# Multi-head attention stages: head outputs turned one step later, values and next tokens in other PSUM banks, ScalarE and VectorE in other orders

**Trace summary.** How to read it: one execution, slowest core, us unless ns; L and a number is a source line. 1 busy time by engine, 2 the same in 40 slices (tenths; PEclk the granted TensorE clock), 3 DMA queues, 4 the chain that set the end, 5 groups by cost and what they waited for, 6 DMA issues and landing times. The chain is left out here.

```text
span 1937.9 us, 34883 instructions
## 1 busy us (share of the span) xinstructions
PE 1737.8 (90%) x11889; PEld 1414.0 (73%) x11889; DVE 1059.4 (55%) x2932; ACT 959.2 (49%) x2488; POOL 281.9 (15%) x248
## 2 busy tenths in 40 slices
PE   4999999848999999699985899999999489999997
PEld 3777778737888888569975677777776377888885
DVE  5666666544422321124434778888786366666654
ACT  3656555625222222122324777777776156655653
POOL 3111112021312211000001001110111411111100
PEclk9999999978999999899995999999998699999999
DMA  6545555433110110313226333434332355555552
GB/s 205 160 144 163 162 166 166 131 115 130 44 66 12 53 44 1 114 38 127 97 79 173 93 95 103 111 77 97 93 89 45 132 183 159 163 167 153 163 148 82
DMA packets 129183, 220.20 MB, mean 114 GB/s; under 512 B 12397, under 2 KB 47690, under 8 KB 129098
## 3 DMA queue, kind: packets, MB, share of 16 engines
q1 hardware_dynamic: 129098, 219.09, 37.7%
HBM read 153.96 MB, written 65.08 MB: 113 GB/s over the span
## 5 line engine op out<-in xcount | busy, mean ns | idle before, releaser
L505 ACT ACTIVATE l_Pb<-ps,l_negmax 128x256 f32<-128x256 f32 x512 | 235.6, 473 | 204.8 <-DVE l_negmax L630 204.8
L607 DVE COPY l_PTb<-ps 128x512 f32<-128x512 f32 x256 | 176.3, 689 | 274.1 <-PE ps L843 273.8
L843 PEld LDWEIGHTS ps<-ident,l_Pb 128*128 128x128 f32 x2048 | 223.1, 142 | 104.5 <-issue 90.6
L843 PE MATMUL ps<-ident,l_Pb 128*128 128x128 f32 x2048 | 283.3, 282 | 1.3 <-ACT l_PTb L490 1.3
L502 ACT ACTIVATE l_Pb<-l_Pb,l_negmax 128x256 f32<-128x256 f32 x512 | 218.5, 497 | 94.3 <-DVE l_negmax L625 93.8
L793 PE MATMUL ps<-l_xT,l_wq 128*128 128x256 f32 x1152 | 216.3, 309 | 20.1 <-DVE l_E L682 6.1
L793 PEld LDWEIGHTS ps<-l_xT,l_wq 128*128 128x128 f32 x1152 | 166.9, 198 | 33.6 <-DVE l_E L682 12.7
L625 DVE CUSTOM_DVE_ANT_0 l_Pb<-ps,l_maskN 128x256 f32<-128x256 f32 x512 | 187.1, 420 | 1.0 <-issue 0.9
L1158 PE MATMUL ps<-mlp_w,mlp_gT 128*128 128x512 f32 x768 | 185.8, 391 | 0.0
L1144 PE MATMUL ps<-mlp_xT,mlp_w 128*128 128x512 f32 x768 | 184.5, 392 | 1.4 <-DVE mlp_xT L1088 1.4
L490 ACT ACTIVATE l_PTb<-ps 128x512 f32<-128x512 f32 x256 | 151.5, 592 | 60.2 <-PE ps L843 58.1
(11 more groups left out here) (167 smaller groups left out, 2408.8 us busy)
## 6 DMA issues: line engine op xcount, KB each, us to landing
split<-l_E SPq DMA_DIRECT2D x64, 512.0 KB, 2.6
l_st<-split SPq DMA_DIRECT2D x128, 256.0 KB
l_cin<-in_ctx SPq DMA_DIRECT2D x32, 512.0 KB, 5.1
l_st<-split SPq DMA_DIRECT2D x128, 128.0 KB
hidden<-l_xo SPq DMA_DIRECT2D x24, 512.0 KB, 3.1
l_xin<-hidden SPq DMA_DIRECT2D x24, 512.0 KB, 4.1
l_xres<-hidden SPq DMA_DIRECT2D x24, 512.0 KB, 4.7
l_qst<-split SPq DMA_DIRECT2D x96, 128.0 KB
```

Of the source, the lines that this page charges most:

```text
L505: last = nc.scalar.activation(Pb[:, t, h], ps[:, B_A + t, (h % 2) * S:(h % 2 + 1) * S], ACT.Exp, bias=negmax[:, t, h:h + 1], accum_out=sum ...
L607: nc.vector.tensor_copy(PTb[:, sp_[1] % 2, 1, 2 * p:2 * p + 2, :], ps[:, B_PT + 1, :].rearrange("p (h s) -> p h s", h=2)).then_inc(sem["dv ...
L843: last = nc.tensor.transpose(ps[:, B_PT + kt, hh * S + t * P:hh * S + (t + 1) * P], Pb[:, t, 2 * p + hh, kt * P:(kt + 1) * P], ident[:])
```

**Old kernel.**

| what | value |
|---|---|
| time, median of 3 runs | 1940.62 us (1939.18 to 1941.68) |
| the profiled execution's own time | 1939.85 us |
| its span | 1937.9 us |
| PE busy | 1737.8 us (90%) |
| DVE busy | 1059.4 us (55%) |
| ACT busy | 959.2 us (49%) |
| POOL busy | 281.9 us (15%) |
| mean granted TensorE clock | 0.957 of full speed |

**Computes.**

```python
def multi_head(x, ctx, mask):            # layers 0, 2, 3, each with its own norms and biases
    q, k, v = x @ Wq, ctx @ Wk, ctx @ Wv # layer 0: x normalised, layer 3: ctx normalised
    scores = einsum('bhqd,bhkd->bhqk', q, k) * scale      # + mask
    out = einsum('bhqk,bhkd->bhqd', softmax(scores), v)
    return x + out @ Wo                  # layer 2: layer norm of this, layer 3: out * tanh(gate)
x = multi_head_0(x, ctx); x = x + mlp(norm(x)); x = single_head_1(x, ctx)
x = multi_head_2(x, ctx); x = multi_head_3(x, ctx)
```

**Modification.** The table of banks is altered: values of tile 1 go to bank 0, turned tokens to banks 1 and 2. The head outputs of step g are turned and divided in step g+1 (those of step 3 in step 0 of the next body) instead of at the end of step g. The turn of y moves from pass 0 to pass NPAIR/2 of step 0. The value product of tile 0 moves from step 3 alone to the passes V_SLOTS. ScalarE takes the exponentials of tile t=1 of a pair one pass later, behind the high parts of query/key and the copy of the head outputs. VectorE takes the low parts of query/key before the copy of the turned probabilities, and values of tile 0 earlier.

```diff
--- before.py
+++ after.py
@@ -154,8 +154,10 @@
     ps, ident = c["ps"], c["ident"]
     B_QK, B_OT, B_A, B_PT = 0, 3, 4, 6
 
-    T_BANK = {("y", 0): 2, ("y", 1): 1, ("BT", 0): 2, ("O", 0): 1, ("BT", 1): 2, ("O", 1): 1, ("BT", 2): 2,
-              ("V", 0): 1, ("x", 0): B_QK, ("x", 1): 2, ("V", 1): 1, ("BT", 3): B_QK, ("c", 0): 2, ("c", 1): 1}
+    T_BANK = {("BT", 3): 2, ("y", 0): 2, ("y", 1): 1, ("BT", 0): 2, ("O", 0): 1, ("BT", 1): 2, ("O", 1): 1, ("BT", 2): 2,
+              ("V", 0): 1, ("x", 0): 1, ("x", 1): 2, ("V", 1): B_QK, ("c", 0): 1, ("c", 1): 2}
+    Y_SLOT = (0, NPAIR // 2)
+    V_SLOTS = [(3, 0), (3, 1), (3, 2)] if GQA else [(2, 1), (3, 0)]
 
     with ExitStack() as ctx:
         al = Buffers(nc, ctx, L["tag"])
@@ -231,7 +233,7 @@
             if v < 0:
                 return [(k, t) for k in lead if k in ("x", "c") for t in range(TT)]
             has = {"y": outp(v), "O": outp(v), "BT": back(v), "V": front(v), "x": nxt(v), "c": nxt(v)}
-            out = [k for k in T_BANK if has[k[0]]]
+            out = [k for k in T_BANK if (outp(v) if k == ("BT", 3) else has[k[0]])]
             return out
 
         def count(v, of=len):
@@ -276,6 +278,13 @@
 
             b, gg = (vf, g - lag) if g >= lag else (vb, g - lag + STEPS)
             return None if b is None else (b, gg)
+
+        def pair_before(vf, vb, g, p):
+
+            now, past = back_step(vf, vb, g, 2), back_step(vf, vb, g, 3)
+            if p:
+                return None if now is None else (*now, p - 1)
+            return None if past is None else (*past, NPAIR - 1)
 
         def unit(b, g, i):
 
@@ -480,9 +489,12 @@
                         if B and p == NPAIR - 1:
 
                             act.wait_ge(sem["pe_pv"], (vb * STEPS + g) + 1)
-                            if g:
-                                act.wait_ge(sem["pe_T"], item_no(v, u, ("BT", g - 1)) + 1)
+                            if g or O:
+                                act.wait_ge(sem["pe_T"], item_no(v, u, ("BT", (g - 1) % STEPS)) + 1)
                             nc.scalar.activation(OTs[:, 0:L["ot"]], ps[:, B_OT, 0:L["ot"]], ACT.Copy).then_inc(sem["act_ot"], 1)
+                        past = pair_before(vf, vb, g, p)
+                        if past is not None:
+                            exponentials(*past, 1)
                         if sp_ is not None:
 
                             n = unit(sp_[0], sp_[1], 2 * p)
@@ -490,28 +502,29 @@
                             nc.scalar.activation(PTb[:, sp_[1] % 2, 0, 2 * p:2 * p + 2, :],
                                                  ps[:, B_PT, :].rearrange("p (h s) -> p h s", h=2),
                                                  ACT.Copy).then_inc(sem["act_pt"], 1)
-                        if O and g == 0 and p == 0:
+                        if O and (g, p) == Y_SLOT:
                             high(v, u, "y", yT)
                         if sa is not None:
-                            for t in range(TT):
-                                n = unit(sa[0], sa[1], 2 * p + t)
-                                act.wait_ge(sem["dve_max"], n + 1)
-                                for h in (2 * p, 2 * p + 1):
-                                    if GQA:
-
-                                        last = nc.scalar.activation(Pb[:, t, h], Pb[:, t, h], ACT.Exp, bias=negmax[:, t, h:h + 1],
-                                                                    scale=-1.0)
-                                    else:
-                                        last = nc.scalar.activation(
-                                            Pb[:, t, h], ps[:, B_A + t, (h % 2) * S:(h % 2 + 1) * S], ACT.Exp,
-                                            bias=negmax[:, t, h:h + 1], accum_out=sums[:, sa[1], t, h:h + 1])
-                                last.then_inc(sem["act_exp"], 1)
+                            exponentials(*sa, p, 0)
                     if v == 0 and g < 2:
 
                         high_weights(2 + g)
                 if N:
                     high(v, u, "x", xT)
                     high(v, u, "c", cT)
+
+            def exponentials(b, g, p, t):
+
+                act.wait_ge(sem["dve_max"], unit(b, g, 2 * p + t) + 1)
+                for h in (2 * p, 2 * p + 1):
+                    if GQA:
+
+                        last = nc.scalar.activation(Pb[:, t, h], Pb[:, t, h], ACT.Exp, bias=negmax[:, t, h:h + 1], scale=-1.0)
+                    else:
+                        last = nc.scalar.activation(
+                            Pb[:, t, h], ps[:, B_A + t, (h % 2) * S:(h % 2 + 1) * S], ACT.Exp,
+                            bias=negmax[:, t, h:h + 1], accum_out=sums[:, g, t, h:h + 1])
+                last.then_inc(sem["act_exp"], 1)
 
             def high_qk(vf, g):
 
@@ -600,21 +613,26 @@
                     sa = back_step(vf, vb, g, 2)
                     sp_ = back_step(vf, vb, g, 3)
                     for p in range(NPAIR):
+                        if F and p == NPAIR - 1:
+                            low_qk(vf, g)
                         if sp_ is not None:
 
                             n = unit(sp_[0], sp_[1], 2 * p + 1)
                             dve.wait_ge(sem["pe_pt"], n + 1)
                             nc.vector.tensor_copy(PTb[:, sp_[1] % 2, 1, 2 * p:2 * p + 2, :],
                                                   ps[:, B_PT + 1, :].rearrange("p (h s) -> p h s", h=2)).then_inc(sem["dve_pt"], 1)
-                        if F and p == NPAIR - 1:
-                            low_qk(vf, g)
-                        if O and g == 0 and p == 0:
+                        if p == 1 and (O if g == 0 else B):
+                            divide(v, u, vo if g == 0 else vb, (g - 1) % STEPS)
+                        if O and (g, p) == Y_SLOT:
                             low(v, u, "y", yT)
+                        if F and (g, p) == (3, NPAIR - 1):
+                            values(v, u, 0)
                         if sa is not None:
                             for t in range(TT):
                                 n = unit(sa[0], sa[1], 2 * p + t)
                                 if GQA and sa[1] == 0 and p == 0 and t == 0:
                                     dve.wait_ge(sem["mask_in"], sa[0] * 16 + 16)
+                                    wait(dve, sem["dve_max"], unit(sa[0], 0, 0))
                                     nc.vector.tensor_copy(maskN[:], mask_next[:]).then_inc(sem["dve_mask"], 1)
                                     dve.wait_ge(sem["dve_mask"], sa[0] + 1)
                                 dve.wait_ge(sem["pe_a"], n + 1)
@@ -632,10 +650,6 @@
                                                             AX_X, ALU.max, negate=True).then_inc(sem["dve_max"], 1)
                     if O and g in (1, 2):
                         add_output(v, u, vo, g - 1)
-                    if F and g == 3:
-                        values(v, u, 0)
-                    if B and g < 3:
-                        divide(v, u, vb, g)
                     if v == 0 and g < 2:
                         low_weights(2 + g)
                 if O and post_ln:
@@ -645,8 +659,6 @@
                     low(v, u, "x", xT)
                 if F:
                     values(v, u, 1)
-                if B:
-                    divide(v, u, vb, 3)
                 if N:
                     low(v, u, "c", cT)
                 if O and post_ln:
@@ -843,9 +855,9 @@
                                         last = nc.tensor.transpose(ps[:, B_PT + kt, hh * S + t * P:hh * S + (t + 1) * P],
                                                                    Pb[:, t, 2 * p + hh, kt * P:(kt + 1) * P], ident[:])
                                 last.then_inc(sem["pe_pt"], 1)
-                        if O and g == 0 and p == 0:
-
-                            pe.wait_ge(sem["dve_T"], ahead(v, u) - (2 if nxt(v - 1) else 0))
+                        if O and (g, p) == Y_SLOT:
+
+                            pe.wait_ge(sem["dve_T"], item_no(v, u, ("BT", 3)) + 1)
                             turn(v, u, "y", y)
                         if F and p < NPAIR - 1:
                             if g == 0 and p == 0:
@@ -879,27 +891,25 @@
                                 pe.wait_ge(sem["dve_T"], item_no(v, u, ("y", g - 1)) + 1)
                                 bank_free(v, u, ("O", g - 1))
                             token_product("O", g - 1, yT, wo, D, part)
-                        if F and g == 3:
-
-                            if p == 0:
+                        if F and (g, p) in V_SLOTS:
+
+                            i = V_SLOTS.index((g, p))
+                            if i == 0:
                                 bank_free(v, u, ("V", 0))
                                 if v == 0:
                                     pe.wait_ge(sem["w_lo"], 3 * KC)
-                            token_product("V", 0, cT, wv, NK, part)
-                    if B and g < 3:
-                        turn_outputs(v, u, vb, g)
```

(10 more changed lines are left out.)

**Outcome.** Change in run time: +3.1%.

| what | before | changed |
|---|---|---|
| time, median (lowest to highest) | 1939.9 us (1938.74 to 1941.68, 4 runs) | 2000.7 us (1998.49 to 2003.63, 4 runs) |
| ratio to the kernel before | 1 | 1.0314, interval 1.0296 to 1.0331 |
| span of the profiled execution | 1937.9 us | 2001.8 us |
| TensorE busy | 1737.8 us | 1759.2 us |
| mean granted TensorE clock | 0.957 | 0.951 |

The kernel is slower by 61 us. The loss is in the three multi-head layers, and of about the same size in each. Up to the MLP's first turn of its input 432.6 us went by before and 453.5 us now. From the first to the last score product of layer 2 it was 444.5 us and is 467.8 us. From there to the end it was 445.7 us and is 466.5 us. Between layers 0 and 2 nothing changed (615.1 and 614.0 us). These stretches are those of the two profiled executions, which differ by 63.9 us.

The account below looks back on a forecast made before the run. TensorE was taken to bound the multi-head stages, so only its idle gaps could be won. Added waits of 51 us less gains of 36 us gave 15 us more: 1955 us, range 1925 to 1975 us.

Parts of the forecast that it names:

- the three new waits: Layers 0 and 3: TensorE waits for delayed exponentials (21 us), for the division before y's turn (22), for VectorE's addition (8).
- layer 2, with four passes, has room between producer and consumer for all of these and should only gain: Layer 2: the three new waits cost nothing there; nearly all of TensorE's gap goes, about 20 us gained.
- any new wait of TensorE costs its full length: Multi-head stages: TensorE bounds them, so each added wait was priced at its own length; only its idle gaps can be won.
- the turn of y behind the division: Layers 0 and 3: y is turned in the pass of VectorE's division; TensorE stands about 1.6 us over 16 bodies, 22 us.
- the scores behind the delayed exponentials: Layers 0 and 3: scores of pass 1, tile 1, need bank 5; 0.5 us in three steps of some 14 bodies, 21 us.
- the value product behind the addition in bank 1: Layers 0 and 3: its first half waits for VectorE's addition after tile 1's output product; 0.7 us in 12 bodies, 8 us.
- The gains: Multi-head layers: waits of TensorE that go, about 20 us in layer 2 and 8 us each in layers 0 and 3.
- The turned head outputs no longer wait: Multi-head layers: the head outputs' turn waits 21.7 us for ScalarE in 31 places; a step later its input is long there.
- The values' wait for their bank: End of the body: this wait of TensorE should go too; no separate size given.
- The body's last wait for query/key parts: End of the body: TensorE's last wait there for these parts should go too; no separate size given.

**Why the prediction was wrong.**

It was forecast that the kernel would be slower by 15 us, 1955 us in a range of 1925 to 1975; it was slower by 61 us, at 2000.7 us. The direction and the three new waits were right, the size was not.

**The main cause.** The turn of y, the head outputs divided by their softmax sums, was put in a pass where VectorE cannot feed it in time (layers 0 and 3), or where it makes VectorE late for the next thing (layer 2). In layer 2, with y turned one pass earlier and the division ahead of it, the kernel took 1976.0 us; in layers 0 and 3, with the division one pass earlier, 1981.0 us; with both, 1959.4 us. So 41 of the 61 us belong to the place of y and of the division before it.

**The step that failed: "layer 2, with four passes, has room between producer and consumer for all of these and should only gain".** It was to gain about 20 us and lost 23.3 us (444.5 to 467.8 us from first to last score product), which is 43 us of the 49 us by which the forecast missed the difference of the profiled executions (63.9 us). The place of y explains 27 us of the 43, since the stage took 441.0 us with y a pass earlier. The other 16 us are gains that did not come: even then the stage is only 3.5 us shorter than before the change. There is room for the turn of y itself: TensorE does not wait for it in pass 2. But its high and low parts are then work of ScalarE and VectorE right ahead of the parts of query and key in pass 3, which TensorE needs first thing in the next step. That wait is 1.4 us at most, 9.2 us over the layer. What made it dear is the clock: in six bodies the trace shows the granted clock at its lower level, 0.50, which is 1.2 of 2.4 GHz, for 3.5 to 7 us from such a stop on. The layer's 3533 matmuls took 433.6 us for 416.0 us. With y a pass earlier they took 413.7 us. The Trainium skill, "TensorE: Matmul & The Clock Gate", Part 1, says that the ratio of the clock gate was measured as half or full and nothing between. The 2 us windows of the changed kernel agree, with 0.50 and 1.00, and other values (0.51, 0.78) only where a window holds a switch. The forecast priced every stop of TensorE at its own length ("any new wait of TensorE costs its full length"); where several stops fall together it was too low, since the matmuls behind them run slow as well.

**The three added waits: right, and nearly right in size.** For the turn of y behind the division 22 us were forecast and 23.6 us measured. For the scores behind the delayed exponentials it was 21 us, and 20.2 measured. For the value product behind the addition in bank 1 it was 8 us, and 12.5 measured. Before the change waits of these kinds took 1.5, 3.5 and 4.2 us. That the second total fits so well is in part luck: some 42 waits of 0.5 us were forecast, and there are 55 of 0.37 us on average. The time for the first is shown: dividing first took 19.7 us off. The second is a wait that is there and is still no net loss. Undoing ScalarE's order cut it to 4.6 us and made the kernel 42 us slower (2042.8 us), and undoing both engines' orders in layers 0 and 3 alone, on top of the two good edits, cost 42 us again (1959.4 to 2001.1 us). The order delays a tile of exponentials so that high and low parts of query and key come sooner, and VectorE, which has the low parts first in a pass, frees bank 1 sooner: with both orders undone the waits for that bank grew from 26.0 to 57.0 us. The forecast counted its cost and none of its gain.

**The gains: half right.** The turned head outputs no longer wait (21.7 to 2.0 us), as forecast. The waits at the end of the body were to go too. The values' wait for their bank went (15.2 us in 24 places), but the turn of the first token tile now waits for VectorE's copy of the values out of bank 1, 18.4 us in 21 places, and the turn of context for the tokens' low parts, 7.0 us. The body's last wait for query/key parts went (4.3 us in layer 2), but with those in the first steps such waits grew there from 5.4 to 9.2 us. Swapping the banks of tokens and context moved most of these waits elsewhere, and the time, 1997.1 us, cannot be told from the changed kernel's. So of the 36 us of gain little was left. Layers 0 and 3 together were forecast at +35 us (51 less 16) and came to +42 us.

**What stays open.** With both edits the kernel is still 1.0 per cent (0.83 to 1.16) above the one before, 11.6 us of it up to the MLP and 13.4 us behind layer 2's scores, while layer 2's score stage is 3.7 us ahead. Of these 25 us, 19 us are idle time of TensorE and the rest slower matmuls. The waits left in layers 0 and 3 are the scores' for exponentials (24.4 us), the value product's for the addition (12.5 us) and the tokens' for the values (13.5 us). Neither the early first half of the value product, which makes the second of these, nor the new banks were undone alone, so how the causes share the rest stays open.

**What to carry to other kernels.**

Where TensorE is busy for some 90 per cent of the time, as here, a moved operation is to be followed through the engines that serve it: it must have its inputs in time, and its own followers must not stand ahead of what TensorE needs next. A wait is not a loss by itself either: ask what its order buys, and run the kernel without that order before the wait is counted as a loss. Price a stop of TensorE with the clock behind it, and look at the granted clock in windows of a few microseconds where stops lie close together; the list of waits leaves that share out.

**What the runs showed of the hardware.**

In layer 2 of the changed kernel the granted clock fell to 0.50 at stops of TensorE that were short and close together. Between 1216 and 1222 us its stops were of 0.21, 0.19, 1.37 and 0.27 us, it was busy for 1.79, 0.79 and 1.37 us of each 2 us, and the clock stayed at 0.50 from about 1220 to 1226.5 us. At the end of a body of the kernel before, with stops of 0.66, 0.33 and 0.57 us, TensorE was busy for 1.34, 1.67 and 1.43 us of each 2 us, and the clock stayed at 1.00:

```profile
1234.00:1236.00 2.00, 1.34 (x13) 1.16 (x11) 2.00 (x11) 1.72 (x4) 0.00 (x0) 1.00 0.10 40
1236.00:1238.00 2.00, 1.67 (x14) 1.41 (x12) 1.96 (x9) 2.00 (x6) 0.00 (x0) 1.00 0.27 97
1238.00:1240.00 2.00, 1.43 (x13) 1.26 (x12) 1.94 (x6) 0.40 (x2) 0.90 (x2) 1.00 0.72 160
```

The 6.5 us at half the clock cost at most about 3 us of matmul time (an estimate), some twice the length of the longest stop. Over the layer it was 17.6 us of slower matmuls against 5.7 us of added idle time.
